# Attention with a mean and a spread: score stretches of 5, 6 and 5 tiles for two heads in place of four stretches of 4

## The chip, the cores and the metric

The kernel runs on one core of a Trainium2 chip. The metric is the device time of one execution, in microseconds (us). The kernel before took 2547.97 us (median of three runs, 2547.1 to 2548.02). The profile shown here comes from one more execution, which took 2546.23 us.

## The reference, cut to what matters

```python
q = einsum('oc,bct->bot', Wq, x) + bq       # 8 batches, 512 channels, 1024 positions
k = einsum('oc,bct->bot', Wk, ctx) + bk
v = einsum('oc,bct->bot', Wv, ctx) + bv     # 16 heads of 32 channels
attn = softmax(where(mask, (q * 32**-0.5) @ k, -inf))   # per head 1024 x 1024
mean = attn @ v
std  = sqrt(relu(attn @ (v * v) - mean * mean))
xn   = instance_norm(x, mask)               # over the 1024 positions of a channel
out  = (xn * std + mean) * mask
```

All data is float32.

## The kernel before

A first part (`project`, the first 543 us) makes q, k and v. Each q and k is split in a high and a low part, so that a score is one matmul over 97 or 99 rows. The second part (`attend`) is what the change touches. It goes through 32 groups; a group is four heads (4 x 32 channels) of one batch. `over_groups` unrolls groups 0 to 2, runs groups 3 to 30 in a loop, and unrolls the last, 31.

A head has 8 tiles of 128 keys by 1024 queries, each worked as two halves of 512 queries. Every engine has its order written out by hand in its own `body(g)`:

- **TensorE** issues pairs. A pair is one max matmul (`max_job`, L141: scores of the head two places ahead, queries on the partitions, into one of four banks of `qk_max`) and one score matmul (`scores`, L1007: 128 keys by 512 queries, into one of three banks of `score`). Four tiles make eight pairs, called a stretch here. After each stretch stand the products of four tiles with v and v squared (`products`, L1019: two 64-column halves of the array at a time, summed in the bank `pv`). The products follow half a head behind the scores. Once a group the row sums of the group before are made (`sums`, L1033).
- **VectorE** reduces each max bank to one column (`take_max`, L151). When the 16 of a head are in, `take_rows` (L159 to L172) makes two rows of maxima, which SyncE copies into `q_sb`, so that the score matmul subtracts the maximum by itself. Two reduces a head add the probabilities of tiles 0 to 2 (`add_first`, L1192). Once a group come `invert` (L1213, L1216) and `take_ab` (L1222).
- **ScalarE** takes the exponential of each score bank (`exp`, L1085), copies `pv` out (`take_pv`, L1092), squares v (`square_v`) and does the element-wise end of an older group (`mean_squared`, `relu`, `normalise`, `root`; `root` loads another table and back, L1119 and L1121).
- **GpSimd** adds the probabilities of tiles 3 to 7 and both partial sums (`add_last`, `total`: L1352, L1356, L1366) and five more passes a group over 128x1024 (L1381 to L1396), 25 in all.
- **SyncE** issues all DMAs, in one order.

The waits that set the pace of a pair are these two (the four banks of maxima, the three of scores):

```python
wait(pe, self.max_taken, self.JOBS * head + n - 3)                    # max_job n: job n - 4 is reduced
wait(pe, probs_ready, TILES_PER_GROUP * g + before_in_bank(i) + 1)    # scores i: its bank's last exp is done
```

Of the kernel before, what the change touches and what calls it, by code (L numbers as in the profile page):

```python
# [51 lines left out]
class Maxima:  # L52
# [4 lines left out]
    QH = 512  # L57
    MASK_ROW, MAX_ROW, ROWS = 3 * HD, 3 * HD + 1, 3 * HD + 3
    JOBS = 16
    SUM_PAIR = 0  # L60
    HI, LO, MAX, HALVES = 0, 8, 16, 32

    def __init__(self, nc, ctx, T, scratch):
        GH = self.GH
        self.KT = T // P
        self.scratch = scratch
        self.nc = nc

        def sb(name, shape, dt):
            return ctx.enter_context(nc.sbuf_tensor(name, shape, dt))  # L70

        def psum(name, shape):
# [8 lines left out]
        self.maxima = sb("maxima", [P, self.HALVES + 2 * self.KT], F32)  # L81
# [62 lines left out]
    def take_max(self, dve, g, j, n):  # L144

        head = 4 * g + j
        dve.wait_ge(self.max_ready, self.JOBS * head + n + 1)
        if n == 0:
            wait(dve, self.rows_done, head)
        at = self.HALVES + n  # L150
        dve.tensor_reduce(self.maxima[:, at:at + 1], self.qk_max[:, (n // 2 + 1) % 2, n % 2, :], AX_X,  # L151
                          ALU.max).then_inc(self.max_taken, 1)

    def take_rows(self, dve, g, j):

        head, KT = 4 * g + j, self.KT
        dve.wait_ge(self.max_taken, self.JOBS * (head + 1))
        halves = self.maxima[:, self.HALVES:self.HALVES + 2 * KT].rearrange("p (n o) -> p n o", o=2)
        dve.tensor_reduce(self.maxima[:, self.MAX:self.MAX + KT], halves, AX_X, ALU.max).then_inc(self.parts_done, 1)  # L159
        dve.tensor_reduce(self.maxima[:, self.HI:self.HI + KT].bitcast(F32R),  # L160
                          halves,
                          AX_X, ALU.max, negate=True).then_inc(self.parts_done, 1)
        dve.wait_ge(self.parts_done, 3 * head + 2)
        with self.nc.allow_low_precision(reason="the low part of a float32r pair"):
            dve.tensor_reduce(self.maxima[:, self.LO:self.LO + KT].bitcast(F32R),
                              self.maxima[:, 0:self.HD].rearrange("p (t n) -> p n t", n=KT)[:, :, 0:3:2],
                              AX_X, ALU.add, negate=True).then_inc(self.parts_done, 1)
        dve.wait_ge(self.parts_done, 3 * head + 3)
        if not (isinstance(head, int) and head == 0):
            last = j - 1  # L170
            dve.wait_ge(self.maxrow_in[last % self.GH], 64 * (g + last // self.GH + 1))
        dve.transpose(self.turned[:, :], self.maxima[:, 0:self.HD]).then_inc(self.rows_done, 1)  # L172
# [5 lines left out]
TILES_PER_PHASE = 8  # L178


def bank_of(i):

    return i % TILES_PER_PHASE % 3


def before_in_bank(i):

    at = i - 1
    while bank_of(at % TILES_PER_GROUP) != bank_of(i):
        at -= 1  # L190
    return at

# [557 lines left out]
def attend(nc, x, out, scratch, sum_rows, recip_rows, norm_ab, mx):  # L750
# [13 lines left out]
    with ExitStack() as ctx:  # L764
# [102 lines left out]
        def exists(f):  # L867

            return not isinstance(f, int) or f >= 0

        def has_head(g, j):

            return not (is_last(g) and j >= GH)
# [4 lines left out]
        def score_at(g, j, i):  # L878

            n = i % TILES_PER_PHASE - 3  # L880
            if is_last(g) and j >= ALONE and 0 <= n < 4:
                return qk_max[:, n // 2, n % 2, :]
            return score[:, bank_of(i), :]

        def pair_of(j):

# [6 lines left out]
        def _(sp):  # L893
# [65 lines left out]
            for n in range(C // P):  # L959
                sp.dma_start(v_t[(LAST - 3 + n) * P:(LAST - 2 + n) * P, :].rearrange(  # L960
                                 "p (h t d) -> p h t d", h=GH, d=HD)[:, :, KT // 2:KT, :],
                             last_v[:, GH * n:GH * n + GH, KT // 2:KT, :]).then_inc(mx.v_stored, 16)

            def body(g):
                for j in range(GH):
                    if j == 0 and not exists(g - 2) and exists(g - 1):
                        sp.wait_ge(mx.v_stored, B * (C // P) * 32)
# [27 lines left out]
        def _(pe):  # L995
            def scores(g, j, kt, half):
# [4 lines left out]
                if is_last(g) and j >= ALONE:  # L1001
                    if n == 3:
                        pe.wait_ge(max_taken, JOBS * HEADS)
                    pe.wait_ge(probs_ready, TILES_PER_GROUP * g + (i - 5 if n == 7 else i - n))
                else:
                    wait(pe, probs_ready, TILES_PER_GROUP * g + before_in_bank(i) + 1)
# [3 lines left out]
            def products(g, j, p):  # L1010

                head = 4 * g + j
                pe.wait_ge(probs_ready, 2 * KT * head + 2 * TILES[p][-1] + 2)
                if p == 0:
                    pe.wait_ge(vsq_ready, 2 * (head + 1))
                    wait(pe, pv_taken, head)
                for kt in TILES[p]:
# [3 lines left out]
                mm.then_inc(pv_done, 1)  # L1021

            def sums(f, jobs):

# [3 lines left out]
                for half, cols in enumerate(halves()):  # L1028
# [1 line left out]
                        pe.wait_ge(late_total, 2 * (GH - LATE) - 1 + half)  # L1030
                        pe.wait_ge(pairs_added, GH - LATE)
                    for h in range(GH):
                        mm = pe.matmul(qk_max[h * HD:(h + 1) * HD, mx.SUM_PAIR, half, :], ones[:, :],  # L1033
                                       added[:, h, cols], start=True, stop=not late or h < LATE)
                    if late:
                        for h in range(LATE, GH):
                            mm = pe.matmul(qk_max[h * HD:(h + 1) * HD, mx.SUM_PAIR, half, :], ones[:, :],
                                           pair_of(h)[:, cols], start=False, stop=True)
                    mm.then_inc(sums_ready, 1)

            def body(g):
                for j in range(GH):
                    head = 4 * g + j
                    for p in range(PHASES):
# [4 lines left out]
                                mx.max_job(pe, g, j + 2, n)  # L1049
                            scores(g, j, n // 2, n % 2)  # L1050
                        if p:
                            products(g, j, p - 1)
                        elif j:
                            products(g, j - 1, PHASES - 1)
                        elif exists(g - 1):
                            products(g - 1, GH - 1, PHASES - 1)
# [4 lines left out]
            products(LAST, GH - 1, PHASES - 1)  # L1061
            sums(LAST, JOBS * HEADS)

        @block.scalar
        def _(act):
# [28 lines left out]
            def take_sums(f):  # L1094
                wait(act, sums_stored, 16 * f)
                for half, cols in enumerate(halves()):
                    act.wait_ge(sums_ready, 2 * f + half + 1)
                    act.activation(sum_sb[:, cols], qk_max[:, mx.SUM_PAIR, half, :], ACT.Copy
                                   ).then_inc(sums_taken, 1)

            def mean_squared(f):
# [38 lines left out]

            act.activation(table[:, :], ones[:, 0:1], ACT.Exp).then_inc(table_back, 1)

            def body(g):
                for j in range(GH):
                    for p in range(PHASES):
                        for kt in TILES[p]:
# [36 lines left out]
        def _(dve):  # L1183
# [101 lines left out]
            def plus_mean_last(half):  # L1285
                cols = halves()[half]
                dve.wait_ge(last_prod, half + 1)
                dve.tensor_tensor(x_last[:, cols], x_last[:, cols], mean[:, cols], ALU.add).then_inc(last_out, 1)

            def body(g):  # L1290
                for j in range(GH):
                    for p in range(PHASES):
                        if has_head(g, j + 2):
# [50 lines left out]
        def _(pool):  # L1344
# [49 lines left out]
            def plus_mean(f):  # L1394
                pool.wait_ge(prod_done, 2 * f + 2)
                pool.tensor_tensor(x_sb, x_sb, mean, ALU.add).then_inc(out_done, 2)  # L1396

            def body(g):
                for j in range(GH):
                    late = is_last(g) and j >= LATE  # L1400
                    if j == 0 and exists(g - 1):
# [69 lines left out]
```

## Time and profile before

| | us |
|---|---|
| median of three runs | 2547.97 |
| the profiled execution | 2546.23 |
| its span, first to last instruction | 2544.4 |
| TensorE busy in the span | 2519.1 (99%) |
| VectorE busy | 2115.1 (83%) |
| ScalarE busy | 1635.3 (64%) |
| GpSimd busy | 1874.9 (74%) |
| one group in the loop, sums to sums | 62.17 |

TensorE's busy time runs from each matmul's start to a modelled end, and these ends overlap, so 99% says that it never stands still for long, not that no time is lost between two matmuls. What a matmul costs is read from the distance of two starts. The granted TensorE clock was 1.00 of full speed, the 2.4 GHz level, in every stretch of the attention part. The other engines' shares are means over both parts of the kernel.

### The profile page before, as it was taken

To read this page: it belongs to the slowest core of one execution; us is meant where nothing else is said; L and a number is where in the kernel's file an instruction comes from. 1 tells how busy PE (TensorE), PEld (TensorE's weight loads), DVE (VectorE), ACT (ScalarE), POOL (GpSimd) and SP (SyncE) were. 2 spreads that over 40 slices of the span, in tenths; PEclk is the share of its full clock that TensorE was granted. 3 is DMA by queue.
4 is the path that set the end of the run, shared out by engine and by line. 5 is a ranking of instruction groups with operands and counts; after the bars stand their busy time and mean duration, and the time that the engine had idled before them with its cause. 6 is when DMAs were issued, how large, how long until landed. Compare 5 with 4: busy or idle time off the path is not lost.

```text
span 2544.4 us, 46944 instructions
## 1 busy us (share of the span) xinstructions
PE 2519.1 (99%) x11016; PEld 1465.7 (58%) x11016; DVE 2115.1 (83%) x3337; ACT 1635.3 (64%) x2997; POOL 1874.9 (74%) x795
## 2 busy tenths in 40 slices
PE   8999999999999999999999999999999999999997
PEld 7888888865555555555555555555555555555553
DVE  7555555579999999999999999999999999999997
ACT  5333333236777777777777777777777777777776
POOL 1000000027899999999999999999999999999997
PEclk9999999999999999999999999999999999999999
DMA  8666666632334333333334333343333343333332
GB/s 294 235 229 222 228 231 227 219 112 77 98 106 106 101 101 101 106 104 101 101 102 107 106 108 104 102 108 101 101 101 101 105 106 105 103 103 103 103 104 80
DMA packets 221086, 327.68 MB, mean 129 GB/s; under 512 B 88892, under 2 KB 141116, under 8 KB 221048
## 3 DMA queue, kind: packets, MB, share of 16 engines
q1 hardware_dynamic: 221048, 327.23, 43.6%
q8 instruction: 18, 0.29, 0.0%
q14 instruction: 20, 0.16, 0.0%
HBM read 190.55 MB, written 101.94 MB: 115 GB/s over the span
## 4 chain that ended last, share of the span: by engine, by line
PE 76%; DVE 1%; POOL 1%; issue 0%; ACT 0%; POOLq 0%; DVEq 0%; ACTq 0%
PE pv L1019 35%; PE qk_max L141 20%; PE score L1007 18%; PE qk_max L1033 2%; DVE maxima L151 0%; POOL last L1356 0%; POOL mean_ L1381 0%; POOL last L1352 0%; DVE probs L1257 0%; POOL added L1366 0%; POOL x_sb L1392 0%; ACT probs L1085 0%; DVE first L1192 0%; POOL x_sb L1396 0%; DVE probs L1239 0%
## 5 line engine op out<-in xcount | busy, mean ns | idle before, releaser
L151 DVE TENSOR_REDUCE maxima<-qk_max 128x1 f32<-128x512 f32 x2048 | 1249.1, 682 | 147.8 <-PE qk_max L141 137.5
L1085 ACT ACTIVATE probs<-score 128x512 f32<-128x512 f32 x2032 | 1022.9, 623 | 236.6 <-PE score L1007 229.6
L1019 PE MATMUL pv<-probs,vv_sb 128*64 128x512 f32 x4096 | 935.1, 598 | 0.0
L1356 POOL TENSOR_TENSOR last<-last,probs 128x1024 f32<-128x1024 f32 x378 | 901.3, 2384 | 32.4
L141 PE MATMUL qk_max<-k_sb,q_sb 97*128 97x512 f32 x2048 | 835.6, 409 | 1.9 <-PEq L212 1.2
L1007 PE MATMUL score<-q_sb,k_sb 99*128 99x512 f32 x2032 | 806.6, 398 | 0.8 <-ACT probs L1085 0.8
L1352 POOL TENSOR_TENSOR last<-probs 128x1024 f32<-128x1024 f32 x126 | 299.6, 2378 | 594.4 <-ACT probs L1085 594.4
L1019 PEld LDWEIGHTS pv<-probs,vv_sb 128*64 128x64 f32 x4096 | 271.3, 136 | 526.1 <-issue 480.3
L141 PEld LDWEIGHTS qk_max<-k_sb,q_sb 97*128 97x128 f32 x2048 | 387.9, 189 | 282.2 <-issue 204.5
L1192 DVE TENSOR_REDUCE first<-probs 128x512 f32<-128x1536 f32 x256 | 484.8, 1895 | 3.7 <-ACT probs L1085 3.7
L1007 PEld LDWEIGHTS score<-q_sb,k_sb 99*128 99x128 f32 x2032 | 385.6, 190 | 107.6 <-ACT probs L1085 33.8
L1366 POOL TENSOR_TENSOR added<-last,first 128x1024 f32<-128x1024 f32 x126 | 299.9, 2380 | 22.0 <-POOL last L1356 20.9
L471 ACT ACTIVATE out_hi<-proj,bqk 128x512 fp32r<-128x512 f32 x128 | 88.0, 689 | 249.2 <-PE proj L699 221.0
L1092 ACT ACTIVATE pv_sb<-pv 128x512 f32<-128x512 f32 x128 | 76.7, 599 | 251.1 <-PE pv L1019 251.1
L582 DVE SCALAR_TENSOR_TENSOR out_lo<-proj,bqk,out_hi 128x512 fp32r<-128x512 f32 x128 | 95.9, 750 | 145.8 <-ACT out_hi L471 145.7
L699 PE MATMUL proj<-in_hi,w_hi 128*128 128x512 f32 x512 | 200.9, 392 | 6.9 <-DVE in_lo L529 6.1
L699 PE MATMUL proj<-in_hi,w_lo 128*128 128x512 f32 x512 | 200.3, 391 | 0.0
L699 PE MATMUL proj<-in_lo,w_hi 128*128 128x512 f32 x512 | 200.2, 391 | 0.0
L699 PEld LDWEIGHTS proj<-in_hi,w_hi 128*128 128x128 f32 x512 | 96.8, 189 | 28.2 <-issue 7.1
L590 DVE TENSOR_TENSOR v_sb<-proj,bv_sb 128x512 f32<-128x512 f32 x64 | 44.3, 692 | 82.4 <-PE proj L699 70.1
L699 PEld LDWEIGHTS proj<-in_hi,w_lo 128*128 128x128 f32 x512 | 96.7, 189 | 20.6
L699 PEld LDWEIGHTS proj<-in_lo,w_hi 128*128 128x128 f32 x512 | 96.8, 189 | 20.0
(97 smaller groups left out, 1732.6 us busy)
## 6 DMA issues: line engine op xcount, KB each, us to landing
q_sb<-q_hi SPq DMA_DIRECT2D x256, 128.0 KB
k_sb<-k_hi SPq DMA_DIRECT2D x256, 128.0 KB
q_hi<-out_hi SPq DMA_DIRECT2D x32, 512.0 KB, 2.7
q_lo<-out_lo SPq DMA_DIRECT2D x32, 512.0 KB, 4.0
k_hi<-out_hi SPq DMA_DIRECT2D x32, 512.0 KB, 2.7
k_lo<-out_lo SPq DMA_DIRECT2D x32, 512.0 KB, 3.5
v_rows<-v_sb SPq DMA_DIRECT2D x64, 256.0 KB, 3.3
k_sb<-k_lo SPq DMA_DIRECT2D x128, 128.0 KB
```

What stands on the lines that cost most here:

```text
L141: pe.matmul(self.qk_max[:, (t + 1) % 2, half, :], self.q_sb[0:self.MAX_ROW, s, t * P:(t + 1) * P], self.k_sb[0:self.MAX_ROW, s, cols], sta ...
L151: dve.tensor_reduce(self.maxima[:, at:at + 1], self.qk_max[:, (n // 2 + 1) % 2, n % 2, :], AX_X, ALU.max).then_inc(self.max_taken, 1)
L471: act.activation(out_hi[:, o % 2, half * HALF:(half + 1) * HALF], ps[t % BANKS][:, :], ACT.Identity, bias=bqk[:, n, o:o + 1]).then_inc(out ...
L582: dve.scalar_tensor_tensor(out_lo[:, o % 2, cols], ps[t % BANKS][:, :], bqk[:, n, o:o + 1], out_hi[:, o % 2, cols].bitcast(F32), ALU.add, ...
L699: mm = pe.matmul(ps[t % BANKS][:, :], lhsT, rhs, start=(n == 0), stop=(n == len(pairs) - 1))
L1007: pe.matmul(score_at(g, j, i), k_sb[0:ROWS, j, kt * P:(kt + 1) * P], q_sb[0:ROWS, j, halves()[half]], start=True, stop=True).then_inc(scor ...
L1019: mm = pe.matmul(pv[64 * half:64 * half + 64, :], vv_sb[:, j, kt, :], probs[:, j % 2, kt, cols], start=(kt == 0), stop=(kt == KT - 1))
L1085: act.activation(probs[:, j % 2, kt, cols], score_at(g, j, i), ACT.Exp, scale=SCALE).then_inc(probs_ready, 1)
L1192: dve.tensor_reduce(first3[:, j % 2, cols], probs[:, j % 2, 0:3, cols].rearrange("p k q -> p q k"), AX_X, ALU.add).then_inc(first_added, 1)
L1352: pool.tensor_tensor(last5[:, :], probs[:, j % 2, 3, :], probs[:, j % 2, 4, :], ALU.add).then_inc(last_added, 1)
L1356: pool.tensor_tensor(last5[:, :], last5[:, :], probs[:, j % 2, kt, :], ALU.add).then_inc(last_added, 1)
L1366: pool.tensor_tensor(added[:, j, :], last5[:, :], first3[:, j % 2, :], ALU.add).then_inc(totalled, 1)
```

## The change

Groups 1 to 30 (`by_fives`) get a second set of bodies. Two heads' 16 tiles of scores stand in stretches of 5, 6 and 5 tiles (`BURSTS`) where there were four stretches of 4. The products behind the six stretches of a group are those of `STRETCHES`: four tiles, eight tiles, four tiles, and the same for the second pair of heads. Groups 0 and 31 keep the old order. The max jobs keep their place beside the scores two heads earlier, so a head's 16 jobs no longer end where a stretch ends; `maxima` gets a second set of columns for this. Score banks are counted from the start of each stretch. The other engines' work moves to the new stretches: `root` stands in one block with `relu` and `normalise` behind the first six-tile stretch; `invert` and `take_ab` stand one stretch apart; GpSimd takes a head's four adds in one row; SyncE's order is written out anew. No arithmetic is added or left out.

```diff
+BURSTS = ((0, 5), (5, 11), (11, 16), (16, 21), (21, 27), (27, 32))
+STRETCHES = ((-1, 4, 8), (0, 0, 8), (1, 0, 4), (1, 4, 8), (2, 0, 8), (3, 0, 4))
...
+def bank_of(i, by_fives):
+    if by_fives:
+        at = [2 * a for a, b in BURSTS if 2 * a <= i < 2 * b][0]
+        return (i - at) % 3
     return i % TILES_PER_PHASE % 3
...
@@ take_max
-            wait(dve, self.rows_done, head)
-        at = self.HALVES + n
+            wait(dve, self.rows_done, head - 1)
+        at = self.HALVES + 2 * self.KT * (j % 2) + n
...
@@ block.sync
+            def body_by_fives(g):
...
+                mx.load_maxrow(sp, g, 1)
+                load_head(g, 3)
+                regroup(g - 1)
+                load_head(g, 4)
+                mx.load_maxrow(sp, g, 2)
+                sums_to_queries(g - 1)
+                mx.load_maxrow(sp, g, 3)
+                load_head(g, 5)
+                recip_to_channels(g - 1)
+                load_head(g, 6)
...
+                load_x(g - 1)
+                mx.load_maxrow(sp, g, 4)
@@ block.tensor
+            def body_by_fives(g):
+                for n, (first, end) in enumerate(BURSTS):
+                    for i in range(2 * first, 2 * end):
+                        j, at = i // JOBS, i % JOBS
+                        if j == 1 and at == 8:
+                            pe.wait_ge(sums_taken, 2 * g)
+                        mx.max_job(pe, g, j + 2, at)
+                        scores(g, j, at // 2, at % 2)
+                    j, first, end = STRETCHES[n]
+                    products(g if j >= 0 else g - 1, j % GH, range(first, end))
+                    if n == 1:
+                        sums(g - 1, JOBS * (4 * g + 2) + 2 * BURSTS[1][1])
@@ block.scalar
+            def body_by_fives(g):
+                for n, (first, end) in enumerate(BURSTS):
+                    for tile in range(first, end):
+                        exp(g, tile // KT, tile % KT)
...
+                    if n == 1:
+                        if exists(g - 2):
+                            relu(g - 2)
+                            normalise(g - 2)
+                            root(g - 2)
+                        take_pv(g, 0)
+                        take_sums(g - 1)
...
@@ block.vector
+            def body_by_fives(g):
+                for n, (first, end) in enumerate(BURSTS):
+                    for i in range(2 * first, 2 * end):
+                        mx.take_max(dve, g, i // JOBS + 2, i % JOBS)
+                    if n % 3:
+                        mx.take_rows(dve, g, 2 * (n // 3) + n % 3 + 1)
+                    if n % 3 < 2:
+                        add_first(g, 2 * (n // 3), n % 3)
+                    if n % 3 > 0:
+                        add_first(g, 2 * (n // 3) + 1, n % 3 - 1)
+                    if n == 3:
+                        invert(g - 1)
+                    if n == 4:
+                        take_ab(g - 1)
@@ block.gpsimd
+            def body_by_fives(g):
+                for n in range(2, 4):
+                    add_last(g - 1, GH - 1, n)
+                total(g - 1, GH - 1)
+                if exists(g - 2):
+                    variance(g - 2)
+                for j in range(GH - 1):
+                    for n in range(4):
+                        add_last(g, j, n)
+                    if j == 0 and exists(g - 2):
+                        times_std(g - 2)
+                        plus_mean(g - 2)
+                    total(g, j)
+                divide(g - 1)
+                for n in range(2):
+                    add_last(g, GH - 1, n)
```

The first place is VectorE's row in the kernel before, in group 1: reduces of max banks (`maxima<-qk_max`), rows of maxima (`maxima<-maxima` and the transpose), sums of probabilities (`first<-probs`).

```order
L1192 TENSOR_REDUCE first<-probs 128x512
L151 TENSOR_REDUCE maxima<-qk_max 128x1 x8
L1192 TENSOR_REDUCE first<-probs 128x512
L151 TENSOR_REDUCE maxima<-qk_max 128x1 x8
L159 TENSOR_REDUCE maxima<-maxima 128x8
L160 TENSOR_REDUCE maxima<-maxima 128x8
L165 TENSOR_REDUCE maxima<-maxima 128x8
L172 STREAM_TRANSPOSE turned<-maxima 128x32
L1192 TENSOR_REDUCE first<-probs 128x512
```

The same place on VectorE in the changed kernel, from the start of group 1:

```order
L150 TENSOR_REDUCE maxima<-qk_max 128x1 x10
L1277 TENSOR_REDUCE first<-probs 128x512
L150 TENSOR_REDUCE maxima<-qk_max 128x1 x12
L159 TENSOR_REDUCE maxima<-maxima 128x8
L160 TENSOR_REDUCE maxima<-maxima 128x8
L165 TENSOR_REDUCE maxima<-maxima 128x8
L172 STREAM_TRANSPOSE turned<-maxima 128x32
L1277 TENSOR_REDUCE first<-probs 128x512 x2
L150 TENSOR_REDUCE maxima<-qk_max 128x1 x10
```

The max banks now come in rows of 10, 12 and 10 instead of 8, and two sums of probabilities stand behind the row of 12.

The second place is TensorE in group 1 before, where the second stretch of the group ends and the next head begins (the names in brackets are the semaphores that an instruction waits for).

```order
L141 MATMUL qk_max<-k_sb,q_sb 128x512 [waits max_taken]
L1007 MATMUL score<-q_sb,k_sb 128x512 [waits probs_ready]
L1019 MATMUL pv<-probs,vv_sb 64x512 [waits pv_taken,vsq_ready,probs_ready]
L1019 MATMUL pv<-probs,vv_sb 64x512 x7
L1033 MATMUL qk_max<-added,ones 32x512 [waits max_taken,totalled]
L1033 MATMUL qk_max<-added,ones 32x512 x7
L141 MATMUL qk_max<-k_sb,q_sb 128x512 [waits max_taken,qk_in3]
L1007 MATMUL score<-q_sb,k_sb 128x512 [waits probs_ready,maxrow_in1]
```

TensorE in the changed kernel, the end of the second stretch of group 1:

```order
L140 MATMUL qk_max<-k_sb,q_sb 128x512 [waits max_taken]
L1047 MATMUL score<-q_sb,k_sb 128x512 [waits probs_ready]
L1059 MATMUL pv<-probs,vv_sb 64x512 [waits pv_taken,vsq_ready,probs_ready]
L1059 MATMUL pv<-probs,vv_sb 64x512 x15
L1073 MATMUL qk_max<-added,ones 32x512 [waits max_taken,totalled]
L1073 MATMUL qk_max<-added,ones 32x512 x7
L140 MATMUL qk_max<-k_sb,q_sb 128x512 [waits max_taken]
L1047 MATMUL score<-q_sb,k_sb 128x512 [waits probs_ready]
```

Sixteen products stand in one row where there were eight, and the waits for the next head's data (`qk_in3`, `maxrow_in1`) have moved into the middle of the stretch.

## Rows read from the trace of the kernel before

**Rows 1.** Page, part 1: engine, busy us, share of the span, instructions.
```profile
PE 2519.1 (99%) x11016; PEld 1465.7 (58%) x11016; DVE 2115.1 (83%) x3337; ACT 1635.3 (64%) x2997; POOL 1874.9 (74%) x795
```

**Rows 2.** Timeline of TensorE: start, us, engine, line, what, how many merged.
```profile
1487.38 1.92 PE L1033 MATMUL qk_max<-added,ones 128*32 128x512 f32 x16
...
1515.88 3.65 PE L1019 MATMUL pv<-probs,vv_sb 128*64 128x512 f32 x16
1519.46 0.50 PE L141 MATMUL qk_max<-k_sb,q_sb 97*128 97x512 f32 x1
1519.81 0.39 PE L1007 MATMUL score<-q_sb,k_sb 99*128 99x512 f32 x1
...
1523.08 0.39 PE L1007 MATMUL score<-q_sb,k_sb 99*128 99x512 f32 x1
1523.40 3.65 PE L1019 MATMUL pv<-probs,vv_sb 128*64 128x512 f32 x16
...
1549.55 1.92 PE L1033 MATMUL qk_max<-added,ones 128*32 128x512 f32 x16
```

**Rows 3.** Timeline of TensorE at the end of the last group.
```profile
2519.28 7.09 PE L1019 MATMUL pv<-probs,vv_sb 128*64 128x512 f32 x32
2526.30 1.48 PE L1033 MATMUL qk_max<-added,ones 128*32 128x512 f32 x10
```

**Rows 4.** Timeline of all engines around the table loads of `root`.
```profile
1500.69 3.65 PE L1019 MATMUL pv<-probs,vv_sb 128*64 128x512 f32 x16
...
1504.28 0.50 PE L141 MATMUL qk_max<-k_sb,q_sb 97*128 97x512 f32 x1
...
1505.35 4.00 ACT L1085 ACTIVATE probs<-score 128x512 f32<-128x512 f32 x8
...
1508.36 3.65 PE L1019 MATMUL pv<-probs,vv_sb 128*64 128x512 f32 x16
```

**Rows 5.** Waits of TensorE's weight loads: for whom, us in total, times, longest.
```profile
PEld qk_max L141 <- DVE maxima L151: 2.1, 4, 1.2
```

**Rows 6.** Timeline of VectorE (in brackets its idle time before).
```profile
1504.82 4.88 DVE L151 TENSOR_REDUCE maxima<-qk_max 128x1 f32<-128x512 f32 x8
1509.61 1.91 DVE L1192 TENSOR_REDUCE first<-probs 128x512 f32<-128x1536 f32 x1
1511.44 0.34 DVE L1213 RECIPROCAL recip_mask<-sum_c 128x32 f32<-128x32 f32 x1
...
1512.10 0.28 DVE L1222 COPY ab<-norm_ab 128x1 f32 x2
1512.48 4.88 DVE L151 TENSOR_REDUCE maxima<-qk_max 128x1 f32<-128x512 f32 x8
...
1518.02 1.88 DVE L1192 TENSOR_REDUCE first<-probs 128x512 f32<-128x1536 f32 x1
...
1527.53 4.87 DVE L151 TENSOR_REDUCE maxima<-qk_max 128x1 f32<-128x512 f32 x8 [0.82 <-PE qk_max L141]
...
1533.15 1.88 DVE L1192 TENSOR_REDUCE first<-probs 128x512 f32<-128x1536 f32 x1
```

**Rows 7.** Timeline of group 0, where VectorE came late: reduces, weight loads (PEld).
```profile
557.77 4.86 DVE L151 TENSOR_REDUCE maxima<-qk_max 128x1 f32<-128x512 f32 x8
558.49 0.19 PEld L141 LDWEIGHTS qk_max<-k_sb,q_sb 97*128 97x128 f32 x1 [1.16 <-DVE maxima L151]
...
560.28 0.19 PEld L141 LDWEIGHTS qk_max<-k_sb,q_sb 97*128 97x128 f32 x1 [0.30 <-DVE maxima L151]
```

**Rows 8.** Timeline of GpSimd over one group.
```profile
1482.89 2.38 POOL L1387 TENSOR_TENSOR sq<-sq,std 128x1024 f32<-128x1024 f32 x1
...
1498.69 2.40 POOL L1352 TENSOR_TENSOR last<-probs 128x1024 f32<-128x1024 f32 x1 [1.07 <-ACT probs L1085]
...
1545.05 2.38 POOL L1387 TENSOR_TENSOR sq<-sq,std 128x1024 f32<-128x1024 f32 x1
```

**Rows 9.** Timeline of ScalarE in a stretch without `root`.
```profile
1520.24 4.03 ACT L1085 ACTIVATE probs<-score 128x512 f32<-128x512 f32 x8 [3.50 <-PE score L1007]
```

**Rows 10.** Timeline of SyncE's queue: two copies of maxima rows (time to issue).
```profile
1518.12 2.62 SPq L130 DMA_DIRECT2D q_sb<-turned  x4
...
1533.26 2.63 SPq L130 DMA_DIRECT2D q_sb<-turned  x4
```

More of the change, by code:

```diff
@@ L80, in __init__ @@
         self.k_sb = sb("k_sb", [P, GH, T], F32R)
-        self.maxima = sb("maxima", [P, self.HALVES + 2 * self.KT], F32)
+        self.maxima = sb("maxima", [P, self.HALVES + 4 * self.KT], F32)
         self.turned = sb("turned", [P, self.HD], F32)
@@ L157, in take_rows @@
         dve.wait_ge(self.max_taken, self.JOBS * (head + 1))
-        halves = self.maxima[:, self.HALVES:self.HALVES + 2 * KT].rearrange("p (n o) -> p n o", o=2)
+        first = self.HALVES + 2 * KT * (j % 2)
+        halves = self.maxima[:, first:first + 2 * KT].rearrange("p (n o) -> p n o", o=2)
         dve.tensor_reduce(self.maxima[:, self.MAX:self.MAX + KT], halves, AX_X, ALU.max).then_inc(self.parts_done, 1)
@@ L178, with before_in_bank @@
 TILES_PER_PHASE = 8
-def bank_of(i):
+BURSTS = ((0, 5), (5, 11), (11, 16), (16, 21), (21, 27), (27, 32))
[4 more added lines that the diff above has]
+        return (i - at) % 3
     return i % TILES_PER_PHASE % 3
-def before_in_bank(i):
+def before_in_bank(i, by_fives, front_by_fives):
     at = i - 1
-    while bank_of(at % TILES_PER_GROUP) != bank_of(i):
+    while bank_of(at % TILES_PER_GROUP, by_fives if at >= 0 else front_by_fives) != bank_of(i, by_fives):
         at -= 1
@@ L869, in exists, with by_fives, sums_pair @@
             return not isinstance(f, int) or f >= 0
+        def by_fives(g):
+            return not isinstance(g, int) or 0 < g < LAST
+        def sums_pair(f):
+            return 1 if by_fives(f) and by_fives(f + 1) or f == 0 else 0
         def has_head(g, j):
@@ L882, in score_at @@
                 return qk_max[:, n // 2, n % 2, :]
-            return score[:, bank_of(i), :]
+            return score[:, bank_of(i, by_fives(g)), :]
         def pair_of(j):
@@ L962, in _, with load_head @@
                              last_v[:, GH * n:GH * n + GH, KT // 2:KT, :]).then_inc(mx.v_stored, 16)
+            def load_head(g, j):
+                mx.load_qk(sp, g, j)
+                load_v(g, j)
+            def body_by_fives(g):
+                if not exists(g - 2):
+                    sp.wait_ge(mx.v_stored, B * (C // P) * 32)
+                mx.load_maxrow(sp, g, 1)
[9 more added lines that the diff above has]
+                if exists(g - 2):
+                    store_out(g - 2)
+                load_x(g - 1)
+                mx.load_maxrow(sp, g, 4)
             def body(g):
+                if by_fives(g):
+                    body_by_fives(g)
+                    return
                 for j in range(GH):
@@ L1005, in scores, with products @@
                 else:
-                    wait(pe, probs_ready, TILES_PER_GROUP * g + before_in_bank(i) + 1)
+                    wait(pe, probs_ready, TILES_PER_GROUP * g + before_in_bank(i, by_fives(g), by_fives(g - 1)) + 1)
                 pe.matmul(score_at(g, j, i), k_sb[0:ROWS, j, kt * P:(kt + 1) * P],
                           q_sb[0:ROWS, j, halves()[half]], start=True, stop=True).then_inc(score_ready, 1)
-            def products(g, j, p):
+            def products(g, j, tiles):
                 head = 4 * g + j
-                pe.wait_ge(probs_ready, 2 * KT * head + 2 * TILES[p][-1] + 2)
-                if p == 0:
+                pe.wait_ge(probs_ready, 2 * KT * head + 2 * tiles[-1] + 2)
+                if tiles[0] == 0:
                     pe.wait_ge(vsq_ready, 2 * (head + 1))
                     wait(pe, pv_taken, head)
-                for kt in TILES[p]:
+                for kt in tiles:
                     for half, cols in enumerate(halves()):
@@ L1020, in products @@
                                        probs[:, j % 2, kt, cols], start=(kt == 0), stop=(kt == KT - 1))
-                mm.then_inc(pv_done, 1)
+                mm.then_inc(pv_done, PHASES * len(tiles) // KT)
             def sums(f, jobs):
@@ L1032, in sums @@
                     for h in range(GH):
-                        mm = pe.matmul(qk_max[h * HD:(h + 1) * HD, mx.SUM_PAIR, half, :], ones[:, :],
+                        mm = pe.matmul(qk_max[h * HD:(h + 1) * HD, sums_pair(f), half, :], ones[:, :],
                                        added[:, h, cols], start=True, stop=not late or h < LATE)
@@ L1060, in _ @@
             over_groups(pe, body)
-            products(LAST, GH - 1, PHASES - 1)
+            products(LAST, GH - 1, TILES[-1])
             sums(LAST, JOBS * HEADS)
@@ L1097, in take_sums @@
                     act.wait_ge(sums_ready, 2 * f + half + 1)
-                    act.activation(sum_sb[:, cols], qk_max[:, mx.SUM_PAIR, half, :], ACT.Copy
+                    act.activation(sum_sb[:, cols], qk_max[:, sums_pair(f), half, :], ACT.Copy
                                    ).then_inc(sums_taken, 1)
```

36 lines of the change are left out of this document (31 added, 5 removed).

## The prediction, made before the changed kernel was run

> **What bounds the kernel now.** I read the page's busy times first, then TensorE's timeline over a group, then what ends its waits, then each other engine's timeline for how far it is from being late. TensorE is busy for 99% of the span, the next engine for 83% [rows 1]. In the loop one group takes 1549.55 - 1487.38 = 62.17 us from sums to sums [rows 2]. It is made of eight stretches. An undisturbed one takes 1523.40 - 1515.88 = 7.52 us: from the first product to the next stretch's first matmul 3.58, and 3.94 from there to the next product [rows 2]. Inside it the 14 steps from the second to the sixteenth matmul take 3.27, so 0.234 each and 0.468 a pair, while the first step takes 0.35, 0.11 more [rows 2]. One stretch of the eight is longer, 1508.36 - 1500.69 = 7.67: there the exponentials start at 1505.35, 1.07 after the stretch (behind `root`), where an undisturbed one has them at 1520.24, 0.78 after [rows 2, 4, 9]. That costs 0.15 a group. The rest of the group, 62.17 - 8 x 7.52 - 0.15 = 1.86, is the sums. VectorE made a max matmul wait four times in the whole run [rows 5]. So TensorE sets the pace, by the lengths of its matmuls and what is lost where pairs and products meet.
>
> **What the change takes away.** Eight products of four tiles' worth in one row take 2526.30 - 2519.28 = 7.02 from first start to the next matmul, against 3.58 for half as many [rows 2, 3]: the second half costs 3.44, so 0.14 of each 3.58 is lost around it. A stretch's pairs take 3.94 - 16 x 0.234 = 0.20 more than their matmuls. One round from pairs to products and back thus loses 0.14 + 0.20 = 0.34. Put together anew from these: a five-tile stretch with four tiles of products is 3.94 + 4 x 0.234 + 3.58 = 8.46; a six-tile one with eight is 3.94 + 8 x 0.234 + 7.02 = 12.83. Four of the one, two of the other and the sums make 33.84 + 25.66 + 1.86 = 61.36. That is 0.81 less than 62.17: 0.66 for two rounds fewer, and 0.15 for `root`, which now stands beside eight tiles' products. Its block ends in time: the exponentials of the six-tile stretch end some 6.8 after its start (0.78, and 4.03 for eight, four more at 0.49 [rows 9]), and the rest fits before the products end at 12.83. Over 30 groups, 29 of them with `root`: 30 x 0.66 + 29 x 0.15 = 24.2 us less, if nothing else comes late.
>
> The Trainium skill, TensorEngine Tiling (Array Packing), Key Properties, says that changing the tiling mode drains TensorE; pairs use all 128 columns, products 64. By that rule alone the sum would stop at the 24.2 less; the 0.34 of a round agrees with it.
>
> **What the change brings.** VectorE reduces a bank every (1509.61 - 1504.82) / 8 = 0.599 [rows 6], and pairs come every 0.468. It catches up during products. Max job n needs job n - 4 reduced, so the question is how long a row of pairs may be before the fourth bank comes late. Rows 7 show what a late bank costs: VectorE started a row of reduces at 557.77, and the fifth max matmul's weights were loaded at 558.49, 0.72 later; three jobs on, 560.28, still at VectorE's pace. A matmul that had to wait so has its weights not loaded ahead, which costs the 0.11 of a stretch's first step. Counted from the stretch's first matmul, the last job n (first is 0) would be due at 0.11 + 0.468 n; its bank is free at 0.54 (1504.82 - 1504.28, VectorE's start [rows 4, 6]) + 0.599 (n - 4) + 0.72 + 0.11, plus whatever VectorE is late at the start of the stretch.
> - Four tiles, n = 7: due 3.39, free 3.17. There is 0.22 to spare, which is why nothing waits now.
> - Five tiles, n = 9: due 4.32, free 4.37. It waits 0.05, plus all lateness.
> - Six tiles, n = 11: due 5.26, free 5.56. It waits 0.30, plus all lateness.
>
> Everything behind that job on TensorE waits too: the last score, then all products.
>
> Now the lateness. VectorE's row behind a stretch: one sum of probabilities 1.83 (1511.44 - 1509.61), rows of maxima 0.75 (1512.48 to 1518.02, less 8 reduces, 4.79) or 0.83 (1527.53 to 1533.15), `invert` 0.66 (1512.10 - 1511.44), `take_ab` 0.28 [rows 6]. By the order of the change, with TensorE's time beside it:
> - first stretch: 10 x 0.599 + 1.83 = 7.82, against 8.46
> - second: 7.19 + 0.83 + 3.66 = 11.68, against 12.83, and 1.86 more of sums
> - third: 5.99 + 0.75 + 1.83 = 8.57, against 8.46 + 0.05 of waiting: late by 0.06
> - fourth: 7.82 + 0.66 = 8.48, against 8.46
> - fifth: 7.19 + 0.75 + 3.66 + 0.28 = 11.88, against 12.83
> - sixth: 5.99 + 0.83 + 1.83 = 8.65, against 8.51: late by 0.14
>
> So the first stretch of a group waits 0.05 + 0.14 = 0.19, the fourth 0.05 + 0.06 = 0.11 (and that lets VectorE be level again), the third and sixth 0.05 each, the second and fifth 0.30 each. Sum: 1.00 a group, 30.0 us over 30 groups. VectorE, whose gaps in each stretch were its cover, is late next.
>
> Bounds of this term. If a bank were free when VectorE starts the next reduce (0.60 after the start in place of 0.72), six tiles would wait 0.18 and five tiles nothing but the part of the lateness (now 0.11 and 0.19) above 0.07: 0.36 + 0.04 + 0.12 = 0.52 a group, 15.6 in all. If each sum of probabilities held VectorE for its recorded 1.90 and all rows of maxima took 0.83, the third and sixth stretches would leave 5.99 + 0.83 + 1.90 - 8.51 = 0.21, and the sum would be 0.20 + 0.60 + 0.42 = 1.22, 36.6 in all. I take 1.00, by the row that shows the wait itself [rows 7].
>
> The Trainium skill, Perfetto Trace Analysis, Optimizing Scalar/DVE Operations, says that the profiled time of a VectorE instruction holds a write acknowledgement that overlaps the next instruction. Whoever reads it to mean that TensorE may go on at the pace of the reduces gets the lower bound, 15.6, and a faster kernel by 8.6; the 558.49 of rows 7 shows that the wait ends after that.
>
> **Edits that I cost at nothing.** ScalarE takes an exponential every 0.49 against 0.468 for a score, with three banks: score n needs exponential n - 3 (0.60 long, by 4.03 for eight at 0.49), free at 0.78 + 0.49 (n - 3) + 0.60 + 0.03 + 0.11 (the 0.03 is 0.72 less a reduce's 4.88 - 7 x 0.599 = 0.69), which is 5.44 for n = 11, against 5.49 due [rows 2, 6, 9]; cover of 0.05, and the max wait of 0.30 stands ahead of it anyway. GpSimd's 25 passes need 62.16 - 1.07 = 61.09 a group at least [rows 8]; the new group's 62.36 leaves 1.27 for waits. Its order now asks for tile 5 of the third head, which comes 8.5 us after tile 4; I follow its passes at 61.09 / 25 = 2.44 from there, and each of the others finds its tiles ready, while `total` of a head ends some 4 us before the exponentials that need it. SyncE's waits for rows of maxima and its 2.62 for each copy [rows 10] leave more than 5 us before the scores that use them, since rows are made two stretches ahead; `regroup`, `sums_to_queries` and `recip_to_channels` are queued between them and are waited for by GpSimd and VectorE only half a group later. The `sums_taken` wait stays at the third pair behind the sums. Groups 0 and 31 keep their order.
>
> **The sum.** -24.2 + 30.0 = +5.8 us. The profiled execution took 2546.23, 1.74 below the median of the runs; from the median it is 2547.97 + 5.8 = 2553.8. I say 2554. What a measurement of this kernel tells from no change is about 0.2%, 5.1 us, so this is only just slower.
>
> **Rivals.**
> - *Gain and wait cancel.* The same mechanism, with the wait between 0.63 and 0.97 a group (-5.1 to +5.1 us). For it: five-tile stretches wait by 0.05, and lateness by 0.06 and 0.14, which are differences of hundredths. Against it: the 0.30 of six tiles is firm. Time near 2549.
> - *The rounds are saved and VectorE keeps up.* Waits below 0.63 a group. For it: the six sums above make 57.1 of 62.36, so VectorE has 5.3 us a group free. Against it: the free time lies behind the six-tile rows, where it helps no bank in the row itself. With no wait at all 2523.8, with the lower bound 2539.4. It decides for faster when the six-tile wait is under 0.18. (The drain rule of the Trainium skill's TensorEngine Tiling page, taken alone, is this case.)
> - *GpSimd becomes the bound.* It is left 1.27 us a group. If its new order waits for tile 5 or for `root`'s result (`times_std`) longer than that, every further us is a us on the exponentials that wait for `totalled`, then on the scores. With 1 us beyond, 2553.8 + 30 = 2584. Against it: it runs behind the exponentials by several us, so waits there are taken from that.
>
> Chances: the forecast with the waits above 0.97 a group 0.47, cancelling 0.32, VectorE keeping up 0.13, GpSimd (or ScalarE's 0.05 of cover gone) on top 0.08. So slower 0.55, within 0.2% 0.32, faster 0.13. The range goes from the middle of the faster cases to the forecast's upper bound with a little of the last case: 2543 to 2563.
>
> **What would show it.** In the changed profile a max matmul's weight load should wait for VectorE at the tenth pair of a five-tile stretch and at the last two of a six-tile stretch; six-tile stretches should take about 5.81 + 0.30 from first matmul to first product, a group from sums to sums 62.36. `root`'s stretch should lose nothing, and eight tiles of products should take 7.02. If six-tile stretches take 5.81, the wait is not there and the kernel is faster; if a score waits for `probs` mid-stretch while GpSimd has no gaps, it is the last rival.

## The result: slower by 0.2%, 5.7 us, with the profile after

The changed kernel took 2553.09 us (median of 18 runs, 2551.3 to 2554.74), the kernel before, run beside it, 2547.4 (18 runs). The ratio is 1.0022, 95% interval 1.0015 to 1.0028. So it is slower, by about as much as forecast (+5.7 for +5.8). The kernel before had medians of 2546.14 to 2547.4 in its groups of runs, so the match to 0.1 us is luck; the lengths of the groups below tell more.

The first row of the page gives busy time, share and instructions of each engine; it answers to [rows 1].

```profile
PE 2525.1 (99%) x11016; PEld 1457.5 (57%) x11016; DVE 2095.1 (82%) x3337; ACT 1637.1 (64%) x2997; POOL 1876.5 (74%) x795
```

Nothing here tells more than before: the same instructions, TensorE at 99%. What changed is how the stretches follow each other. TensorE's timeline over one group, products and sums only, answers to [rows 2].

```profile
1497.32 1.92 PE L1073 MATMUL qk_max<-added,ones 128*32 128x512 f32 x16
1504.12 3.65 PE L1059 MATMUL pv<-probs,vv_sb 128*64 128x512 f32 x16
1512.64 3.65 PE L1059 MATMUL pv<-probs,vv_sb 128*64 128x512 f32 x16
1522.37 7.09 PE L1059 MATMUL pv<-probs,vv_sb 128*64 128x512 f32 x32
1534.32 3.65 PE L1059 MATMUL pv<-probs,vv_sb 128*64 128x512 f32 x16
1542.95 3.65 PE L1059 MATMUL pv<-probs,vv_sb 128*64 128x512 f32 x16
1552.67 7.09 PE L1059 MATMUL pv<-probs,vv_sb 128*64 128x512 f32 x32
1559.69 1.92 PE L1073 MATMUL qk_max<-added,ones 128*32 128x512 f32 x16
```

From sums to sums this group takes 1559.69 - 1497.32 = 62.37; the 29 groups in a row take 62.25 to 62.38, on the mean 62.34, where those before took 62.17. Take from each distance between rows what stands at its head (3.58 for four tiles' products, 7.02 for eight, 1.86 for the sums) and the time of each stretch's pairs is left (us, up to the first product). In the order of the rows these are the third to the sixth stretch, then the first and the second of the next group:

| stretch | tiles | without a wait | forecast | measured |
|---|---|---|---|---|
| third | 5 | 4.88 | 4.93 | 4.94 |
| fourth | 5 | 4.88 | 4.99 | 4.94 |
| fifth | 6 | 5.81 | 6.11 | 6.15 |
| sixth | 5 | 4.88 | 4.93 | 4.93 |
| first | 5 | 4.88 | 5.07 | 5.05 |
| second | 6 | 5.81 | 6.11 | 6.14 |

The waits of the whole run (who waits, for whom, us in total, times, longest) show the new one, and answer to [rows 5].

```profile
PEld qk_max L140 <- DVE maxima L150: 84.0, 328, 1.1
POOL added L1469 <- DVE first L1277: 28.6, 30, 1.0
POOL last L1459 <- ACT probs L1141: 13.9, 30, 1.1
PEld score L1047 <- ACT probs L1141: 5.1, 16, 0.7
```

Four waits of weight loads of max matmuls for VectorE became 328, eleven a group: three in each six-tile stretch, one at the tenth pair of three of the five-tile stretches, and two (the ninth and tenth pair) in the first stretch, where VectorE begins late. The 84.0 us are not lost time: the load engine is idle for some of the time between two matmuls anyway. Where the wait bites is seen in the weight loads of a six-tile stretch, the one that ends at 1552.67: its first job, and jobs 8 to 11 with the first product behind them.

```profile
1546.53 0.19 PEld L140 LDWEIGHTS qk_max<-k_sb,q_sb 97*128 97x128 f32 x1 [0.81 <-issue]
...
1550.21 0.19 PEld L140 LDWEIGHTS qk_max<-k_sb,q_sb 97*128 97x128 f32 x1
...
1550.81 0.19 PEld L140 LDWEIGHTS qk_max<-k_sb,q_sb 97*128 97x128 f32 x1 [0.22 <-DVE maxima L150]
...
1551.40 0.19 PEld L140 LDWEIGHTS qk_max<-k_sb,q_sb 97*128 97x128 f32 x1 [0.30 <-DVE maxima L150]
...
1552.00 0.19 PEld L140 LDWEIGHTS qk_max<-k_sb,q_sb 97*128 97x128 f32 x1 [0.30 <-DVE maxima L150]
...
1552.67 0.20 PEld L1059 LDWEIGHTS pv<-probs,vv_sb 128*64 128x64 f32 x4 [0.37 <-issue]
```

From 1550.21 on the loads stand 0.60, 0.59 and 0.60 apart, VectorE's pace, where a pair takes 0.468. Three jobs wait (9, 10 and 11), each further behind its due time than the one before. What the stretch pays is the lag of the last, 0.33, and not the sum of the three idle times, 0.82.

### The profile page after: what moved, and what is told of

It is laid out like the page before. It is cut to its first block, busy times and chain, and to the rows that moved or that the text cites. A ratio compares the mean times of both kernels' runs of the same rounds, so it can differ in the third digit from the quotient of the medians.

```text
span 2550.6 us, 46887 instructions
## 1 busy us (share of the span) xinstructions
PE 2525.1 (99%) x11016; PEld 1457.5 (57%) x11016; DVE 2095.1 (82%) x3337; ACT 1637.1 (64%) x2997; POOL 1876.5 (74%) x795
## 4 chain that ended last, share of the span: by engine, by line
PE 76%; DVE 1%; POOL 1%; issue 0%; ACT 0%; POOLq 0%; DVEq 0%; ACTq 0%
PE pv L1059 35%; PE qk_max L140 21%; PE score L1047 18%; PE qk_max L1073 2%; DVE maxima L150 0%; POOL last L1459 0%; DVE first L1277 0%; POOL mean_ L1484 0%; DVE probs L1342 0%; POOL last L1455 0%; POOL x_sb L1495 0%; POOL added L1469 0%; ACT probs L1141 0%; POOL x_sb L1499 0%; DVE probs L1324 0%
## 5 line engine op out<-in xcount | busy, mean ns | idle before, releaser
L1459 POOL TENSOR_TENSOR last<-last,probs 128x1024 f32<-128x1024 f32 x378 | 900.9, 2383 | 43.8 <-ACT probs L1141 13.9
L1059 PE MATMUL pv<-probs,vv_sb 128*64 128x512 f32 x4096 | 921.9, 597 | 0.0
L140 PE MATMUL qk_max<-k_sb,q_sb 97*128 97x512 f32 x2048 | 854.7, 419 | 1.9 <-PEq L219 1.2
L1059 PEld LDWEIGHTS pv<-probs,vv_sb 128*64 128x64 f32 x4096 | 276.5, 137 | 544.0 <-issue 515.8
L1277 DVE TENSOR_REDUCE first<-probs 128x512 f32<-128x1536 f32 x256 | 479.1, 1892 | 3.6 <-ACT probs L1141 3.6
L1469 POOL TENSOR_TENSOR added<-last,first 128x1024 f32<-128x1024 f32 x126 | 299.6, 2378 | 44.5 <-DVE first L1277 28.6
```

The source lines that it names most:

```text
L140: pe.matmul(self.qk_max[:, (t + 1) % 2, half, :], self.q_sb[0:self.MAX_ROW, s, t * P:(t + 1) * P], self.k_sb[0:self.MAX_ROW, s, cols], sta ...
L1277: dve.tensor_reduce(first3[:, j % 2, cols], probs[:, j % 2, 0:3, cols].rearrange("p k q -> p q k"), AX_X, ALU.add).then_inc(first_added, 1)
L1459: pool.tensor_tensor(last5[:, :], last5[:, :], probs[:, j % 2, kt, :], ALU.add).then_inc(last_added, 1)
L1469: pool.tensor_tensor(added[:, j, :], last5[:, :], first3[:, j % 2, :], ALU.add).then_inc(totalled, 1)
```

## The experiments

With each group of runs the kernel before ran again: 2546.14 is its median beside the first four kernels, 2546.23 beside the next three, 2546.52 beside the last. A ratio compares a kernel with the runs beside it. The lengths of groups are from one trace of each kernel.

**VectorE's reduces made shorter, in the changed kernel and in the one before.** The same edit in both:

```
-        dve.tensor_reduce(self.maxima[:, at:at + 1], self.qk_max[:, (n // 2 + 1) % 2, n % 2, :], AX_X,
+        dve.tensor_reduce(self.maxima[:, at:at + 1], self.qk_max[:, (n // 2 + 1) % 2, n % 2, 0:384], AX_X,
```

> The changed kernel with each max reduce over 384 of its 512 columns (the maxima then leave out a quarter of the keys). A reduce should take between three quarters of 0.60 (0.45) and 0.53. Theory (max matmuls wait for VectorE, and two rounds and the stall behind root are saved): the waits go, a group takes 61.36 in place of 62.37, and the time is 24 us under that of before: about 2523. Rival 1 (GpSimd, whose passes need about 61.0 a group, or the long rows of products cost the time): VectorE's pace changes nothing, about 2553. Rival 2 (nothing is saved by fewer rounds, only VectorE's waits were added): about 2547.

> The kernel before with the same shorter reduces (384 of 512 columns). Theory: its eight-pair stretches leave 0.22 us to spare, so nothing changes: within 1.5 us of before. Rival: VectorE's pace costs the kernel before too, then it gets faster by more than 5 us.

The changed kernel: 2523.32 us, ratio 0.991 (0.9895 to 0.9925), 22.8 us under the kernel before where 24 was expected; its reduces come every 0.467. The kernel before with the shorter reduces: 2545.3, ratio 0.9999 (0.999 to 1.0008). TensorE's timeline of the first, from sums to sums:

```profile
1483.85 1.93 PE L1073 MATMUL qk_max<-added,ones 128*32 128x512 f32 x16
...
1545.21 1.92 PE L1073 MATMUL qk_max<-added,ones 128*32 128x512 f32 x16
```

61.36, the group that was worked out without waits (the six stretches differ from their parts by up to 0.04, both ways), and no weight load of a max matmul waits for VectorE between 1000 and 2400 us. So both terms of the sum are there at once: the rearrangement is worth 62.17 - 61.36 = 0.81 a group, and VectorE's pace takes 62.34 - 61.36 = 0.98 of the changed one. That the same edit moves neither the time nor the group of the kernel before by more than a trifle (62.15 for 62.17) shows that VectorE held nobody up there.

**The square root left out, in both.**

```
-                act.activation(std, sq[:, :], ACT.Sqrt).then_inc(std_done, 1)
+                act.activation(std, sq[:, :], ACT.Copy).then_inc(std_done, 1)
```

> The kernel before with a plain copy in place of the square root of root (the square root is left out, and with it two table loads of 1.28 us). Theory: the 7.67 us stretch becomes 7.52, 29 times 0.15, so 4.4 us less: about 2543. Rival (the stretch is longer for another reason): no change.

> The changed kernel with the square root left out in the same way. Theory: root's block already ends beside the eight tiles of products, so nothing changes: within 1.5 us of the changed kernel, 2553. Rival (root still holds TensorE somewhere): about 2549.

Before: 2543.6, ratio 0.999 (0.9981 to 0.9999); after: 2552.3, ratio 1.0027 (1.0016 to 1.0037), which is the changed kernel's own (1.0022, 1.0015 to 1.0028); its groups take 62.35 where the changed kernel's take 62.34. In the first, the sums:

```profile
1487.19 1.92 PE L1033 MATMUL qk_max<-added,ones 128*32 128x512 f32 x16
...
1549.22 1.92 PE L1033 MATMUL qk_max<-added,ones 128*32 128x512 f32 x16
```

62.03 a group, 0.14 less than 62.17 (62.03 to 62.05 in the groups in a row). That is `root`'s stall, and the changed kernel doesn't have it: the second term of the gain is right (0.14 for 0.15). The time fell by 2.5 and not by the 4.4 expected: 29 times 0.14 are 4.1, and in the profiled execution the first sums came 1.53 us later than in that of before (618.72 for 617.19), in a part of the program that the edit doesn't touch. That this holds for the median too was not measured.

**A small reduce more on VectorE, at two places.** (Its result goes to a column `pad` that nobody reads.) In the one kernel it stands ahead of the sum of probabilities behind the third and sixth stretch, in the other behind the second and fifth:

```
+                    if n in (2, 5):          # the other kernel: (1, 4)
+                        dve.wait_ge(probs_ready, 2 * KT * (4 * g + 2 * (n // 3) + n % 3 - 1) + 2 * 3)
+                        dve.tensor_reduce(pad[:, :], probs[:, n % 3 - 1, 0, 0:128], AX_X, ALU.add)
```

> The changed kernel with one more small VectorE reduce (128 columns, result unused; I expect about 0.2 us) behind the third and the sixth stretch of each group, where VectorE is already late for the next stretch. Theory (lateness is added whole to the wait of the last pair of the next stretch): twice 0.2 a group, 30 groups: 12 us more than the changed kernel, about 2565, and with a measured pitch d of the reduce 60 times d. Rival (TensorE is held by the sum of VectorE's work, or not by VectorE at all): the same as the next run.

> The changed kernel with the same two extra reduces a group behind the second and the fifth stretch, where VectorE has about 1 us or more to spare before the next. Theory: nothing changes, within 1.5 us of the changed kernel, 2553. Rival (the sum of VectorE's work counts): as much more as the run before, about 2565.

Behind the third and sixth: 2564.14, ratio 1.0069 (1.0055 to 1.0083). Behind the second and fifth: 2553.12, ratio 1.0026 (1.0016 to 1.0036), no difference from the changed kernel's 1.0022. The two ran beside each other and are 11.0 apart. In the first, VectorE's timeline behind the third stretch:

```profile
1512.98 0.24 DVE L1384 TENSOR_REDUCE pad<-probs 128x1 f32<-128x128 f32 x1
1513.14 1.90 DVE L1278 TENSOR_REDUCE first<-probs 128x512 f32<-128x1536 f32 x1
1514.96 6.06 DVE L150 TENSOR_REDUCE maxima<-qk_max 128x1 f32<-128x512 f32 x10
```

and TensorE's with it:

```profile
1510.65 3.65 PE L1060 MATMUL pv<-probs,vv_sb 128*64 128x512 f32 x16
...
1519.34 3.65 PE L1060 MATMUL pv<-probs,vv_sb 128*64 128x512 f32 x16
...
1541.02 3.65 PE L1060 MATMUL pv<-probs,vv_sb 128*64 128x512 f32 x16
...
1549.82 3.65 PE L1060 MATMUL pv<-probs,vv_sb 128*64 128x512 f32 x16
```

The extra reduce holds VectorE for 1513.14 - 1512.98 = 0.16, so 60 x 0.16 = 9.6 us were to be expected in all. The pairs of the fourth stretch take 1519.34 - 1510.65 - 3.58 = 5.11 (4.94 without it), those of the first 5.22 (5.05): 0.17 each, passed on whole. The group is 62.70, 0.36 over 62.34, and 30 x 0.36 = 10.8. The same instruction where VectorE has time to spare costs nothing. So lateness is paid at the next row, and the places the prediction named are the ones that have no slack. The second kernel also answers for GpSimd: there VectorE's sum comes to GpSimd later (it waits 34.4 us for it in all, 28.6 in the changed kernel, and 9.7 for 13.9 for a tile of probabilities), and the time stays.

**Seven stretches.** If a round costs 0.34 and a row of ten pairs only 0.05, then seven stretches of nine and ten pairs (cut at half tiles), with two heads' eight tiles of products only once, should beat both kernels. VectorE's sums of probabilities are moved with it, so that only the second stretch has two; ScalarE goes by half tiles, and SyncE issues the copy of the fourth row of maxima earlier. The core of the edit:

```
-BURSTS = ((0, 5), (5, 11), (11, 16), (16, 21), (21, 27), (27, 32))
-STRETCHES = ((-1, 4, 8), (0, 0, 8), (1, 0, 4), (1, 4, 8), (2, 0, 8), (3, 0, 4))
+BURSTS = ((0, 9), (9, 18), (18, 28), (28, 37), (37, 46), (46, 55), (55, 64))
+STRETCHES = ((-1, 4, 8), (0, 0, 8), (1, 0, 4), (1, 4, 8), (2, 0, 4), (2, 4, 8), (3, 0, 4))
```

> A new order by the theory: seven stretches a group of 9, 9, 10, 9, 9, 9 and 9 pairs (half tiles), eight tiles of the first head's products behind the second, and VectorE's sums of probabilities moved so that no stretch but the second holds more than one. By the theory nine pairs leave 0.09 to spare and ten wait 0.05; one round is saved (0.34) and the stall behind root (0.15), so a group takes 61.75 and the time is 30 times 0.44 less 1 or so under before: about 2535. GpSimd needs 61.0 a group in any order, and here its sums of two heads come due within 1 us of each other, so it may take back some. Rival (a stretch over eight pairs always costs about what a round saves): about 2547.

2541.04, ratio 0.998 (0.9971 to 0.9989): faster than before by 0.2%, 5.2 us, but not the 11 expected. The sums stand at 1484.07 + 7.02 and again at 1545.97 + 7.02, 61.90 apart; the groups take 61.90 or 61.96, 61.94 on the mean, where 61.75 was worked out. In TensorE's timeline the stretch ahead of the eight tiles' products is the one too long:

```profile
1537.83 3.65 PE L1059 MATMUL pv<-probs,vv_sb 128*64 128x512 f32 x16
...
1545.50 0.39 PE L1047 MATMUL score<-q_sb,k_sb 99*128 99x512 f32 x1
1545.97 7.09 PE L1059 MATMUL pv<-probs,vv_sb 128*64 128x512 f32 x32
```

Its nine pairs take 1545.97 - 1537.83 - 3.58 = 4.56, others of nine 4.39 to 4.45, and from the last score to the first product it is 0.47 where [rows 2] have 0.32. These products need the exponential of a half tile behind which only two pairs stand in the stretch.

**Seven stretches, cut elsewhere**, so that four pairs stand behind that half tile (it is the fifth from the end, as the expectation counts):

```
-BURSTS = ((0, 9), (9, 18), (18, 28), (28, 37), (37, 46), (46, 55), (55, 64))
+BURSTS = ((0, 10), (10, 20), (20, 29), (29, 38), (38, 47), (47, 56), (56, 64))
```

> The seven stretches again, but cut at half tiles 10, 20, 29, 38, 47 and 56, so that the last half tile of head 0 is scored five pairs before the end of the second stretch and not two. Nothing is left out. My theory of the seven stretches' missing 0.15 us a group (61.90 measured, 61.75 worked out) is that the products of head 0 wait for ScalarE's exponential of that half tile (its burst of nine pairs took 4.56 us where the others took 4.41). Then here that wait is gone, the two stretches of ten pairs wait about 0.05 us each for VectorE instead, and the group is 62.17 - 0.49 + 0.10 = 61.78 us, 30 x 0.39 = 11.7 us less than before: about 2535 us, and no weight load of the products waits for ScalarE. Rival: the 0.15 us belongs to the seventh round or to the products themselves, wherever the cuts lie: then the group stays at 61.90 or a little above (61.95 with one more stretch of ten pairs) and the time at 2540 to 2542 us.

The sums of the group before also go to another pair of max banks here. 2540.71, ratio 0.9976 (0.9966 to 0.9987). The time is what the rival said, and the group is 61.91 or 61.92, but not for the rival's reason. TensorE's timeline, products and one max matmul:

```profile
1519.66 3.65 PE L1059 MATMUL pv<-probs,vv_sb 128*64 128x512 f32 x16
1527.18 3.65 PE L1059 MATMUL pv<-probs,vv_sb 128*64 128x512 f32 x16
...
1530.76 0.50 PE L140 MATMUL qk_max<-k_sb,q_sb 97*128 97x512 f32 x1
...
1535.80 3.65 PE L1059 MATMUL pv<-probs,vv_sb 128*64 128x512 f32 x16
...
1544.31 7.09 PE L1059 MATMUL pv<-probs,vv_sb 128*64 128x512 f32 x32
```

The 0.15 is gone from where it was: the ten pairs ahead of the eight tiles' products take 1544.31 - 1535.80 - 3.58 = 4.93, as expected of ten. But the other ten pairs take 1535.80 - 1527.18 - 3.58 = 5.04, 0.11 more. VectorE came to them late:

```profile
1523.78 4.88 DVE L150 TENSOR_REDUCE maxima<-qk_max 128x1 f32<-128x512 f32 x8
...
1529.41 1.90 DVE L1279 TENSOR_REDUCE first<-probs 128x512 f32<-128x1536 f32 x1
1531.40 6.07 DVE L150 TENSOR_REDUCE maxima<-qk_max 128x1 f32<-128x512 f32 x10
```

It begins 1531.40 - 1530.76 = 0.64 after the first matmul, against 0.54 on time, because the stretch ahead has only eight pairs (7.52) for its row of reduces, a row of maxima and a sum. So one loss was exchanged for another of the same kind as in the changed kernel. What the 0.15 of the first cut was is seen in its timeline (ScalarE, then the products' first weight load):

```profile
1545.07 1.64 ACT L1143 ACTIVATE probs<-score 128x512 f32<-128x512 f32 x3
...
1545.94 0.23 PEld L1059 LDWEIGHTS pv<-probs,vv_sb 128*64 128x64 f32 x4 [0.47 <-issue]
```

The exponential of the half tile is the first of the three; singly it is recorded from 1545.07 to 1545.73. The profile names no releaser for the load, because the wait is not the load's own: ahead of these products TensorE's sequencer takes three waits one after the other (for the probabilities, for v squared, for `pv`). In the trace the sequencer's instruction that waits for the probabilities is recorded at 1545.76, 0.04 after the end of the exponential and 0.48 after the sequencer's instruction ahead of it; the next wait follows 0.10 later and the load 0.08 after that. In the second cut the same instruction stands 0.10 after the one ahead of it, and 0.45 before the load. So the exponential did hold these products up, as the expectation of the second cut said, and what it missed was VectorE's lateness. The waits view doesn't show this: between 1000 and 2400 us it names ScalarE for 68 weight loads of products in both kernels, and these follow the last score at the usual 0.32 to 0.33.

## Why the prediction was right

*The gain.* The forecast was 0.81 a group without waits, 0.66 for two rounds and 0.15 for `root`. The shortened reduces give 61.36 for the forecast's 61.36, and the kernel without the square root 0.14 for 0.15. The mechanism is as forecast.

*The price.* The waits were to be 1.00 a group. Measured in the group shown: 62.37 - 61.36 = 1.01; over all groups 0.98. By stretch 0.06, 0.06, 0.34, 0.05, 0.17 and 0.33, for 0.05, 0.11, 0.30, 0.05, 0.19 and 0.30 (in the order of the table). Terms were off by up to 0.05 and their errors cancel in the sum; that the sum is right to 0.02 is in part luck. The rows of 557.77 and 558.49 [rows 7], taken from a group in which VectorE was late for another reason, gave the price of a late bank right, and the lower bound (a bank free when the next reduce starts) is out: by it six tiles would wait 0.18.

*The lateness.* Two details are off by hundredths, in opposite directions. VectorE's timeline after:

```profile
1529.93 6.07 DVE L150 TENSOR_REDUCE maxima<-qk_max 128x1 f32<-128x512 f32 x10 [1.55 <-PE qk_max L140]
...
1536.75 1.88 DVE L1277 TENSOR_REDUCE first<-probs 128x512 f32<-128x1536 f32 x1
1538.55 6.07 DVE L150 TENSOR_REDUCE maxima<-qk_max 128x1 f32<-128x512 f32 x10
```

The sixth stretch ends with VectorE at 1538.55, when the first stretch's pairs had begun at 1534.32 + 3.58 = 1537.90: 0.65 after, so 0.11 late against the forecast's 0.14. After the third stretch it was not late at all (1508.24 - 1507.70 = 0.54 after the first matmul) against the forecast's 0.06. The six-tile stretches made up for it with 0.03 to 0.04 each more than forecast: three jobs wait there and not two. How the one makes the other was not tried.

*The covers.* ScalarE's exponentials were to hold nobody up, and they now hold up less: waits of scores for them fell from 161 to 16, since `root` stands beside eight tiles' products (the kernel before without the square root has 16 too). GpSimd was to have 1.27 a group for waits. It spends 0.42 + 0.95 in its timeline:

```profile
1518.25 7.31 POOL L1459 TENSOR_TENSOR last<-last,probs 128x1024 f32<-128x1024 f32 x3 [0.42 <-ACT probs L1141]
1526.51 2.37 POOL L1469 TENSOR_TENSOR added<-last,first 128x1024 f32<-128x1024 f32 x1 [0.95 <-DVE first L1277]
```

The first is the wait for the third head's tile 5 that was foreseen, the second, for VectorE's sum of that head, was not. Together 1.37, for the 1.27 that it was left by 61.09 a group: GpSimd is close to having no time left. The kernel with shortened reduces, 0.98 a group faster, shows that it did not set the 62.34 either: there no wait for VectorE's sum is left in the whole run, those for ScalarE at that line are two, and GpSimd keeps up with 61.36. So its waits came from the pace that VectorE set. With hardly a wait left at 61.36, it may be the next to hold up a shorter group, which was not tried.

*The sum.* +5.8 was worked out, +5.7 measured; by the groups alone it is 30 x 0.17 = 5.1. In the traces the last sums come at 2532.47, before at 2526.30 [rows 3]: 6.17 later, of which 0.79 is there before the first product (552.82 for 552.03) and 5.1 in the groups; the remaining 0.3 lies in the first and last groups.

*The rivals.* "VectorE keeps up" is what the shortened reduces make of the kernel (22.8 less than before, for 24.2 worked out); at full reduces it is refuted. "Gain and wait cancel" ended at 0.97 a group, and the measured waits are 0.98: by that bound the case was decided narrowly.

## What to carry to other kernels

When stretches are made longer to save rounds, work out for each engine behind them how far it falls back within one row, and compare that with the buffers it has: here four banks, 0.599 for a reduce and 0.468 for a pair allow nine to ten pairs. Spare time that lies behind the row (VectorE is idle for 6 us of a group) does not help inside it. A half tile that the next products need should not be scored last: with two pairs behind it they waited 0.15, with four they did not. The gain can be had where the row stops at that length: seven rounds of nine and ten pairs are 0.2% faster, six rounds of ten and twelve 0.2% slower.

## What the runs showed of the hardware

- Idle time put down to a releaser is not what is lost: in the six-tile row three loads wait, their idle times add to 0.82, and the row gets 0.33 longer, the lag of the last. Nor is every loss put down to a releaser: the 0.15 of the first seven stretches is "issue" in the profile, because it was TensorE's sequencer that waited.
- Waits that stand one behind the other in the program are taken in turn by TensorE's sequencer: in the first seven stretches the load came 0.22 after the end of the exponential that it needed, 0.04 to the first wait's record, 0.10 to the second and 0.08 to the load.
- The part ahead of the first group's products differs by up to 3.0 us between the profiled executions: the first product is at 552.03 before, 552.82 after, 554.79 and 551.79 in the two kernels with a reduce more, 554.52 and 552.34 in the two of seven stretches. Differences of medians stood 1.6 to 1.7 us from what the groups add up to (2.5 for 4.1, 5.2 for 6.9, 5.8 for 7.5), a third of a change of 0.2%. The lengths of the groups, the same to about 0.1 us within a run, told more than the medians.
